# Part of the one-hot lookups moved to gathers, the table split in pieces, embeddings stored in pairs

## What was changed

The seven tables that come first in the list of one-hot tables are still looked up by one-hot matmuls for all tiles; the five others by one-hot for tiles 1 to 3 only, with tile 0 gathered (61 gathers in place of 56). ScalarE copies `table_hi` in halves into two PSUM banks that the first layer uses later, and VectorE subtracts from that mirror in four pieces, one behind every second compare. `emb` holds the two samples of a pair next to each other. The first gram stands behind eight one-hot tables, its copies are all made by ScalarE, and the dense vectors are placed two tables earlier.

```diff
+FULL = 7
+FIRST_TILE = [0] * FULL + [1] * (NH - FULL)
+LO_EVERY = 2
-GATHER_TABLES = [t for t in range(TABLES) if t not in ONEHOT_TABLES]
+GATHER_TABLES = [t for t in range(TABLES) if t not in ONEHOT_TABLES] + ONEHOT_TABLES[FULL:]
...
-    sizes = [4, 4, 4, 2] if t < TILES - 1 else [4, 4, 4, 1, 1]
+    sizes = [4, 4, 4, 4, 3] if t == 0 else [4, 4, 4, 2] if t < TILES - 1 else [4, 4, 4, 1, 1]
...
-ORDER = [("onehot", 0), ("onehot", 1), ("onehot", 2), ("onehot", 3), ("transpose", 0, 0),
-         ("onehot", 4), ("transpose", 0, 1), ("onehot", 5), ("onehot", 6), ("transpose", 0, 2),
-         ("onehot", 7), ("transpose", 0, 3), ("onehot", 8), ("transpose", 1, 0),
-         ("onehot", 9), ("transpose", 1, 1), ("onehot", 10), ("onehot", 11), ("transpose", 1, 2),
-         ("gram", 0), ("transpose", 1, 3), ("transpose", 2, 0), ("gram", 1), ("dense", 0),
-         ("transpose", 2, 1), ("layer1", 0, 0), ("layer1", 0, 1), ("transpose", 2, 2), ("transpose", 2, 3),
+ORDER = [("onehot", 0), ("onehot", 1), ("onehot", 2), ("transpose", 0, 0), ("onehot", 3), ("transpose", 0, 1),
+         ("onehot", 4), ("transpose", 0, 2), ("onehot", 5), ("transpose", 0, 3), ("onehot", 6), ("transpose", 0, 4),
+         ("onehot", 7), ("gram", 0), ("transpose", 1, 0), ("onehot", 8), ("transpose", 1, 1),
+         ("onehot", 9), ("transpose", 1, 2), ("onehot", 10), ("transpose", 1, 3), ("transpose", 2, 0),
+         ("onehot", 11), ("transpose", 2, 1), ("gram", 1), ("dense", 0), ("layer1", 0, 0), ("layer1", 0, 1),
+         ("transpose", 2, 2), ("transpose", 2, 3),
...
-        emb = sb("emb", [P, BATCH, SLOTS])
+        emb = sb("emb", [P, BATCH // PAIR, SLOTS, PAIR])
...
+        def copied_by_act(fill):
+            return fill < GRAM_FILLS or fill % 2 == 0
...
-                            vectors = emb[:, first:first + PAIR, :].rearrange("d j b -> d (j b)")
+                            vectors = emb[:, pair, :, :].rearrange("d b j -> d (b j)")
...
+            def mirror(i, half):
+                if i >= 1:
+                    act.wait_ge(lo_halves, 2 * (i - 1) + half + 1)
+                act.wait_ge(hi_ready, hi_done(i))
+                nc.scalar.copy(hi_mirror[half][0:PARTS_1H, :],
+                               table_hi[:, i % 2, half * width // 2:(half + 1) * width // 2].bitcast(F32)) \
+                         .then_inc(hi_mirrored, 1)
...
-                    nc.vector.tensor_scalar(onehot[:, i % 2, c, :], match_ids[0:PARTS_1H, i, :],
+                    nc.vector.tensor_scalar(onehot[:, i % 2, c, served(i)], match_ids[0:PARTS_1H, i, served(i)],
                                             row_numbers[:, c:c + 1], None, ALU.is_equal).then_inc(onehot_ready, 1)
-                dve.wait_ge(hi_ready, hi_done(i))
-                nc.vector.tensor_tensor(table_lo[:, i % 2, :], table_raw[:, i % RAW, :],
-                                        table_hi[:, i % 2, :].bitcast(F32), ALU.subtract).then_inc(lo_ready, 1)
+                    if c % LO_EVERY == LO_EVERY - 1:
+                        half, last_of_half = divmod(c // LO_EVERY, 2)
+                        if not last_of_half:
+                            dve.wait_ge(hi_mirrored, 2 * i + half + 1)
+                        piece = slice((c + 1 - LO_EVERY) * D, (c + 1) * D)
+                        place = (c + 1 - LO_EVERY) * D - half * width // 2
+                        lo = nc.vector.tensor_tensor(table_lo[:, i % 2, piece], table_raw[:, i % RAW, piece],
+                                                     hi_mirror[half][0:PARTS_1H, place:place + LO_EVERY * D],
+                                                     ALU.subtract)
+                        if last_of_half:
+                            lo.then_inc(lo_halves, 1)
```

More of the change, by code:

```diff
@@ L31 @@
 NH = len(ONEHOT_TABLES)
+FULL = 7
+FIRST_TILE = [0] * FULL + [1] * (NH - FULL)
 RAW = 4
-GATHER_TABLES = [t for t in range(TABLES) if t not in ONEHOT_TABLES]
+LO_EVERY = 2
+GATHER_TABLES = [t for t in range(TABLES) if t not in ONEHOT_TABLES] + ONEHOT_TABLES[FULL:]
 NG = len(GATHER_TABLES)
-SLOT_FEATURES = [0] + [t + 1 for t in GATHER_TABLES] + [t + 1 for t in ONEHOT_TABLES]
-FIRST_1H_SLOT = 1 + NG
+SLOT_FEATURES = [0] + [t + 1 for t in GATHER_TABLES] + [t + 1 for t in ONEHOT_TABLES[:FULL]]
+ONEHOT_SLOT = [SLOT_FEATURES.index(t + 1) for t in ONEHOT_TABLES]
+GATHERED = [NG] + [NG - (NH - FULL)] * (TILES - 1)
+FIRST_ROW = [sum(GATHERED[:t]) for t in range(TILES)]
 def slot_groups(t):
-    sizes = [4, 4, 4, 2] if t < TILES - 1 else [4, 4, 4, 1, 1]
-    assert sum(sizes) == NG
+    sizes = [4, 4, 4, 4, 3] if t == 0 else [4, 4, 4, 2] if t < TILES - 1 else [4, 4, 4, 1, 1]
+    assert sum(sizes) == GATHERED[t]
     starts = [1 + sum(sizes[:g]) for g in range(len(sizes))]
@@ L101 @@
          ("layer1", 3, 0), ("layer1", 3, 1), ("layer2", 3), ("layer3", 3)]
-DENSE_PLACED_AFTER = ("onehot", 6)
+DENSE_PLACED_AFTER = ("onehot", 4)
 UNITS = [s for s in ORDER if s[0] in ("onehot", "transpose")]
@@ L109, in units_before_gram @@
     n = sum(s in UNIT_OF for s in ORDER[:ORDER.index(("gram", t))])
-    assert all(UNIT_OF[s] < n for s in UNITS if s[0] == "onehot" or s[1] <= t)
+    assert all(UNIT_OF[s] < n for s in UNITS if (FIRST_TILE[s[1]] if s[0] == "onehot" else s[1]) <= t)
     return n
@@ L134, in sem @@
             return ctx.enter_context(nc.semaphore(name))
-        emb = sb("emb", [P, BATCH, SLOTS])
+        emb = sb("emb", [P, BATCH // PAIR, SLOTS, PAIR])
         dense_sb = sb("dense_sb", [P, BATCH])
-        rows = sb("rows", [P, TILES, NG, D])
+        rows = sb("rows", [P, sum(GATHERED), D])
         gather_ids = sb("gather_ids", [P, TILES, NG], I32)
@@ L168, in dlrm_tower, with served @@
         layer1_bank = [psum(f"layer1_bank{i}") for i in range(2)]
+        hi_mirror = layer1_bank
         layer2_bank = onehot_bank
+        def served(i):
+            return slice(FIRST_TILE[i] * P, BATCH)
         def bank_of(step):
@@ L199, in dlrm_tower @@
         hi_ready = sem("hi_ready")
-        lo_ready = sem("lo_ready")
+        hi_mirrored = sem("hi_mirrored")
+        lo_halves = sem("lo_halves")
         onehot_ready = sem("onehot_ready")
@@ L230, in hi_done, with gram_copied, wait_tile_copied @@
             return i + 2
+        def copied_by_act(fill):
+            return fill < GRAM_FILLS or fill % 2 == 0
+        def gram_copied(fill):
+            by_act = copied_by_act(fill)
+            return (gram_copied_act if by_act else gram_copied_dve,
+                    sum(copied_by_act(f) == by_act for f in range(fill + 1)))
+        def wait_tile_copied(queue, t):
+            queue.wait_ge(*gram_copied(GRAM_FILLS * (t + 1) - 2))
+            queue.wait_ge(*gram_copied(GRAM_FILLS * (t + 1) - 1))
         def store_quad(queue, t, q):
             column, place = divmod(q, PAIR)
-            first = column * P // COLUMNS + place * SLOTS
+            first = column * P // COLUMNS + place
             queue.dma_start(
                 scratch[(t * QUADS + q) * SLOTS * ROW:(t * QUADS + q + 1) * SLOTS * ROW].rearrange("(p x) -> p x", p=SLOTS),
-                gram_rows[first:first + SLOTS, t % 2, place, :]).then_inc(quad_stored[(t, q)], 16)
+                gram_rows[first:first + PAIR * SLOTS - 1:PAIR, t % 2, place, :]).then_inc(quad_stored[(t, q)], 16)
         def pair_source(t, q, i, k):
@@ L266, in load_table @@
                 if i >= RAW:
-                    sp.wait_ge(lo_ready, i - RAW + 1)
+                    sp.wait_ge(lo_halves, 2 * (i - RAW + 1))
                 source = tables[ONEHOT_TABLES[i]].rearrange("(p c) d -> p (c d)", c=CHUNKS_1H)
@@ L284, in _ @@
                 load_table(i)
-                if i == 5:
+                if i == 4:
                     sp.dma_start(dense_sb[:, :], dense).then_inc(dense_loaded, 16)
@@ L297, in _ @@
                 own = range(QUADS) if t < TILES - 1 else range(QUADS // 2)
-                sp.wait_ge(gram_copied_act, GRAM_FILLS // 2 * (t + 1))
-                sp.wait_ge(gram_copied_dve, GRAM_FILLS // 2 * (t + 1))
+                wait_tile_copied(sp, t)
                 for q in own:
@@ L327, in _ @@
                         pool.indirect_dma_start(
-                            rows[:, t, slot - 1, :], None, tables[GATHER_TABLES[slot - 1]],
+                            rows[:, FIRST_ROW[t] + slot - 1, :], None, tables[GATHER_TABLES[slot - 1]],
                             bass.IndirectOffsetOnAxis(ap=gather_ids[:, t, slot - 1:slot], axis=0),
@@ L331, in _ @@
             t = TILES - 1
-            pool.wait_ge(gram_copied_act, GRAM_FILLS // 2 * TILES)
-            pool.wait_ge(gram_copied_dve, GRAM_FILLS // 2 * TILES)
+            wait_tile_copied(pool, t)
             for q in range(QUADS // 2, QUADS):
@@ L354, in fill_onehot @@
                     pe.wait_ge(onehot_ready, i * CHUNKS_1H + c + 1)
-                    nc.tensor.matmul(bank[:, :], table_hi[:, i % 2, c * D:(c + 1) * D], onehot[:, i % 2, c, :],
-                                     start=(c == 0), stop=False)
```

(46 more changed lines are left out.)

## The program it belongs to

```python
e = jnp.stack([tbl_0[ids[:, 0]], ..., tbl_25[ids[:, 25]]], axis=1)
combined = jnp.concatenate((dense_features[:, None, :], e), axis=1)      # 512 x 27 x 128
interactions = jnp.einsum('bfd,bgd->bfg', combined, combined)
z = jnp.concatenate((dense_features, interactions[:, iu, ju]), axis=1)   # upper triangle, 351 pairs
h = jnp.concatenate([z, dense_features], axis=1)
h = jnp.maximum(h @ W_top1 + b_top1, 0.0)                                # 607 -> 512
h = jnp.maximum(h @ W_top2 + b_top2, 0.0)                                # 512 -> 256
y = h @ W_top3                                                           # 256 -> 1
```

## Where the time went without the edit

| | before |
|---|---|
| median of 3 runs (lowest, highest) | 156.33 us (155.85, 158.9) |
| the profiled execution's own time | 155.19 us |
| its span in the profile | 153.4 us |
| TensorE busy (matmuls) | 107.7 us, 70% |
| VectorE busy | 62.2 us, 41% |
| ScalarE busy | 52.5 us, 34% |
| GpSimd busy | 80.0 us, 52% |
| chain that ended last | TensorE 35%, GpSimd 25%, issue 25%, DMA 10% |

### Its profile

One profiled execution on the slowest core, in us unless ns is written; L12 is line 12 of the kernel. 1 busy time (PEld: TensorE's weight loads), 2 busy tenths in 40 slices (PEclk: granted clock), 3 DMA queues, 4 the chain that ended last, 5 costly groups with the idle time before them and its releaser, 6 DMA issues.

```text
span 153.4 us, 2433 instructions
## 1 busy us (share of the span) xinstructions
PE 107.7 (70%) x984; PEld 89.7 (59%) x984; DVE 62.2 (41%) x132; ACT 52.5 (34%) x65; POOL 80.0 (52%) x68
## 2 busy tenths in 40 slices
PE   5899799999999149952221101176996999789793
PEld 5677578876777037840201000065995989589592
DVE  0889999999999990000000000011111301013112
ACT  3303668655988511350000000114145226431010
POOL 4787988997988987777777777000000000002400
PEclk9999999999999978995555555555699999999999
DMA  2799999999999821121122111002222031003200
GB/s 70 196 242 235 230 227 229 238 218 206 208 215 213 187 70 41 51 51 51 56 61 55 51 51 51 17 0 76 63 87 67 11 112 39 0 4 97 47 4 1
DMA packets 10177, 15.84 MB, mean 103 GB/s; under 512 B 4415, under 2 KB 6476, under 8 KB 10165
## 3 DMA queue, kind: packets, MB, share of 16 engines
q1 hardware_dynamic: 8213, 11.72, 33.8%
q0 software_dynamic: 1952, 3.95, 10.6%
HBM read 14.17 MB, written 1.50 MB: 102 GB/s over the span
## 4 chain that ended last, share of the span: by engine, by line
PE 35%; POOL 25%; issue 25%; DMA 10%; ACT 2%; DVE 1%; ACTq 0%; POOLq 0%
POOL rows L327 25%; PE gram_bank L385 14%; DMA rows<-tbl,gather_ids 6%; PE layer_bank L413 5%; PE transpose_bank L370 4%; PE onehot_bank L427 4%; PE onehot_bank L355 3%; ACT emb L505 2%; PE onehot_bank L359 2%; PE layer_bank L399 2%; DMA pair_scratch<-gram_rows 2%; DMA pairs<-pair_scratch 1%; PE onehot_bank L438 1%; DMA gather_ids<-ids 1%; POOL pairs L251 1%
## 5 line engine op out<-in xcount | busy, mean ns | idle before, releaser
L327 POOL DMA_INDIRECT rows<-tbl,gather_ids x56 | 76.4, 1365 | 17.9 <-issue 16.8
L385 PE MATMUL gram_bank<-emb 128*54 128x54 f32 x512 | 21.8, 239 | 32.0 <-issue 28.8
L545 DVE TENSOR_SCALAR onehot<-match_ids,row_numbers 125x512 fp32r<-125x512 int16 x96 | 39.1, 477 | 3.9 <-DMA match_ids<-onehot_ids 3.9
L385 PEld LDWEIGHTS gram_bank<-emb 128*54 128x54 f32 x512 | 19.0, 153 | 35.4 <-issue 31.1
L472 DVE COPY gram_rows<-gram_bank 128x432 f32<-128x432 f32 x8 | 4.9, 607 | 63.7 <-remote 43.7
L355 PE MATMUL onehot_bank<-onehot,table_hi 125*128 125x512 f32 x96 | 27.7, 435 | 1.5 <-ACT emb L495 0.8
L359 PE MATMUL onehot_bank<-onehot,table_lo 125*128 125x512 f32 x96 | 25.2, 405 | 0.5 <-DVE table_lo L548 0.4
L235 POOL DMA_DIRECT2D pair_scratch<-gram_rows x2 | 1.1, 566 | 43.8 <-DVE gram_rows L472 43.8
L355 PEld LDWEIGHTS onehot_bank<-onehot,table_hi 125*128 125x128 f32 x96 | 19.0, 208 | 7.0 <-ACT emb L495 1.5
L505 ACT COPY emb<-transpose_bank 128x512 f32<-128x512 f32 (+2 forms) x17 | 17.3, 1046 | 14.5 <-PE transpose_bank L370 14.5
L359 PEld LDWEIGHTS onehot_bank<-onehot,table_lo 125*128 125x128 f32 x96 | 18.3, 195 | 6.2 <-DVE table_lo L548 2.3
(11 more groups left out here) (25 smaller groups left out, 31.5 us busy)
## 6 DMA issues: line engine op xcount, KB each, us to landing
table_raw<-tbl SPq DMA_DIRECT2D x11, 448.0 KB
match_ids<-onehot_ids SPq DMA_DIRECT2D x12, 128.0 KB, 10.8
pair_scratch<-gram_rows SPq DMA_DIRECT2D x14, 91.1 KB
rows<-tbl,gather_ids POOLq DMA_INDIRECT x56
w_pairs<-w_pairs SPq DMA_DIRECT2D x1, 702.0 KB
table_raw<-tbl SPq DMA_DIRECT2D x11, 52.0 KB
pairs<-pair_scratch SPq DMA_DIRECT2D x14, 39.0 KB
w_dense_parts<-w_dense SPq DMA_DIRECT2D x1, 512.0 KB
```

The lines of the kernel that those rows point to most:

```text
L327: pool.indirect_dma_start(rows[:, t, slot - 1, :], None, tables[GATHER_TABLES[slot - 1]], bass.IndirectOffsetOnAxis(ap=gather_ids[:, t, sl ...
L385: last = nc.tensor.matmul(gram_bank[fill % 2][column * P // COLUMNS:column * P // COLUMNS + PAIR * SLOTS, n * PAIR * SLOTS:(n + 1) * PAIR ...
L545: nc.vector.tensor_scalar(onehot[:, i % 2, c, :], match_ids[0:PARTS_1H, i, :], row_numbers[:, c:c + 1], None, ALU.is_equal).then_inc(oneho ...
```

## Measured

The kernel now needs 12.6% more time.

The changed kernel takes 174.98 us (median of 10 runs, 172.88 to 176.1) against 156.09 us of the kernel before (10 runs, 154.28 to 160.42): a ratio of 1.126, 95% interval 1.118 to 1.133. A kernel's executions fall into a faster and a slower state: the medians are over all of them, while the ratios with an interval compare the faster ones alone and so are not the quotients of the medians. The profiled execution took 174.11 us, with a span of 172.3 us (153.4 us before).

The account below looks back on a forecast made before the run. The prediction took GpSimd's row gathers, and TensorE crawling until they end, as the bound: half of 23.5 us back, less 6 us for five more gathers, and 3 us off the tail, take 156.3 to 147 us, range 135 to 161 us.

Parts of the forecast that it names:

- That the gathers hold TensorE: First gram: TensorE starts at 67.53 us and gets no steady work until 101.05 us, held by GpSimd's gathers.
- The size of what the gathers win: GpSimd's gathers: half of 23.5 us lost beside VectorE returns, 12 us; five more cost 6 us.
- And so the end follows them: End of the kernel: it moves with the last gather, which comes 6 us earlier.
- The way to a slower kernel: One-hot stage: first gram crawls until the last gather, four tables (16 us) fall behind, giving 163 us; slower 0.22.
- The compares: VectorE's one-hot compares: 4.8 us less, off the path, but shortening the stretch in which gathers are disturbed.

## Review

### Why the prediction was wrong

The main cause: the subtraction's operand in PSUM lets GpSimd issue its gathers back to back, one every 1.25 us, from about 12 us on. Some 8 to 10 us after that pace is reached (from 12.3 to 20.5 us here, from 58.8 to 69.0 us in the kernel before) TensorE hardly moves any more, and its count of filled banks reaches VectorE and ScalarE 30 to 63 us after its matmuls' recorded ends, so that both stand idle for 58.8 us. With that one operand back in SBUF, and all else of the change kept, the kernel took 157.45 us (156.98 us for the kernel before on the same chip, 174.98 us for the changed one); with mirror, pieces and pairs alone, without the new order and table split, it took 175.54 us; and with the whole change, its PSUM operand included, but GpSimd held back by one short write before each gather, it took 145.39 us.

In the kernel before, that pace came only when VectorE was done with the tables, at 57.6 us (GpSimd's timeline: start us, us, idle before):

```profile
55.52 2.93 POOL L327 DMA_INDIRECT rows<-tbl,gather_ids  x1 [0.30 <-issue]
58.75 0.94 POOL L327 DMA_INDIRECT rows<-tbl,gather_ids  x1 [0.30 <-issue]
```

- **That the gathers hold TensorE: right.** The prediction read this from the first gram of the kernel before, in which TensorE crawls (single matmuls up to 2.8 us apart) from 69 to 101 us, while the gathers run out. With one short write before each gather of the kernel before, which puts them 1.65 us apart or more, the crawl went and the kernel took 133.54 us (0.842, interval 0.835 to 0.849), though its last gather started 6 us later.
- **The size of what the gathers win: too small.** The prediction gave half of the 23.5 us back by which the gathers were stretched, and so the last gather 6 us earlier. The mean gather fell from 1365 to 964 ns, 19 ns over the median of 945, and the last one started at 79.0 us in place of 94.9 us, 16 us earlier with five more of them. The Trainium skill, page "GPSIMD Engine Reference", section Specifications, says that GpSimd's SBUF interfaces are shared with VectorE and that VectorE's instructions with two SBUF inputs contend for them. The traces agree: with the same pieces reading two SBUF operands the mean gather was 1090 ns, with one operand in PSUM 964 ns.
- **"And so the end follows them": the step that failed.** The prediction let the kernel's end move with the last gather, and TensorE lose nothing by their faster pace. It took the crawl as a delay that lasts until the last gather, wherever that is, and costs only what stands behind it now. But what starts the crawl is the pace of the gathers, and the change brings that pace forward. Before, the gathers came every 2.2 us on average while VectorE worked (26 of them started before 58 us), TensorE kept up, and the full pace came when the one-hot stage was nearly done; only the first gram was caught. After, the full pace begins in the second table, and eight of twelve tables fall behind the gathers. Counted along the trace, after against before: the last gather ends at 79.9 us (95.9: 16.0 us less); from there to the end of the last stop, which is the release of VectorE and ScalarE at 87.46 us after and TensorE's steady work at 101.05 us before, 7.5 us (5.2: 2.4 us more); from there to the second gram 41.3 us, with eight tables and the first gram in it (6.0: 35.3 us more); from there to the end 43.5 us (46.4: 2.9 us less). Together 18.9 us more, which is the difference of the two spans.
- **The way to a slower kernel: the right kind, for a wrong reason.** It let four tables fall behind, because the first gram stands ahead of them, and gave 163 us. The order was not it: with the operand in SBUF that same order, a crawl in the first gram until the gathers end, and four tables behind it gave 157.45 us, no loss. With the operand in PSUM the stop comes eight tables before the end of the stage, by the pace.
- **The compares: right and without effect.** The tables of three tiles shorten VectorE's compares (two of 384 columns take 0.73 us, two of 512 0.87 us), and the pair layout halves ScalarE's copies (a mean of 582 ns, 655 ns at most, in place of 1206 ns for those of one-hot results). All of that lies in a stage that now waits.

What stays open is the path on which gathers hold up TensorE. Two things are late, the matmuls themselves (single ones 0.7 to 2.8 us apart) and the news of them. For the news the changed kernel's trace has a sign of its own: the raises of the count by the third table, the first transposes, the fourth table and the second transposes are recorded at 87.36, 88.81, 88.97 and 89.03 us, though the matmuls that make them end, by their records, at 24.8, 25.2, 63.5 and 73.7 us. The last two raises lie 0.06 us apart, where the next table and the transposes behind it lie 0.44 us apart (95.83 and 96.27 us); this points to raises that were held back and came in a bunch. The kernel before has it too: the first quarter of its first gram ends at 68.63 us by the records, and ScalarE sees it at 98.27 us. Nor does the pace alone say when a stop ends: the changed kernel's first one ended at 49.66 us, with gathers still coming every 1.25 us. The same loads without GpSimd, as plain DMAs from another queue, were not tried.

### What to carry to other kernels

A contention that slows one engine may be what keeps another alive: before taking it away, look in the trace for a stretch in which the slowed engine already runs free, and see what the others do there. Here the kernel before had such a stretch, with 33 us of a crawling TensorE in it, and the change spread it over the stage with the most work. Where a trace shows such a crawl, pace the stream of gathers to what the other engines bear (here one every 1.65 us, not one every 1.25 us) before making it faster; a write of zeros of half a microsecond before each gather took 16% off the time of the kernel before.

### What the hardware showed that was not expected

- In the kernel before, between gathers one every 1.25 us and one every 1.65 us lies the difference between a TensorE that crawls and one that loses 0.2 us here and there: the first gram took over 33 us at the one pace, 4.7 us at the other.
- VectorE and ScalarE, waiting for the same count of TensorE, were released at the same instant (49.66 and 87.46 us), 30 and 63 us after the recorded end of the matmul that raises it, and the second release came 7.5 us after the last gather's issue had ended.
- GpSimd's writes between gathers are not free to VectorE: with one write per gather a mean compare took 802 ns in the changed kernel and 628 ns in the kernel before, in place of 459 and 477 ns.
